# Later spreads of the decay tiles, the norm's passes at other places of VectorE's program, and score products in halves

### What does this kernel compute?

```python
def step(h, inp):
    a_t, gb_t, c_t, x_t = inp
    h = a_t[:, :, None, None] * h + x_t[..., None] * gb_t[:, :, None, :]
    y = jnp.einsum('bhpn,bhn->bhp', h, c_t) + D[None, :, None] * x_t
    return (h, y)
...
y = ys.transpose(1, 0, 2, 3) * jax.nn.silu(z)
return jnp.einsum('bsk,dk->bsd', y.reshape(b, s, D_INNER), W_out)
...
xn = _layernorm(x, axis=-1)
x = x + _L0_attn_ref(xn, ...) + _L0_ffn_ref(xn, ...)
```

### What does the change do?

The spreads of decay tiles 3 and 4 and of the second tile of exponentials (`spread_ecum(1)`) move from the end of `tail` to the start of `main`; together with tiles 5 and 6 they now wait for the first score product of the chunk, where tiles 5 and 6 waited for an earlier transposition. GpSimd's mask of tile 3 moves behind the turn as well. On VectorE, the statistics of the four batches stand in two groups, two and two, instead of four groups; the four Newton passes (`refine`) stand late in the fifth group instead of in the middle of the sixth; the normalization of two batches each stands in the middle of groups six and seven. ScalarE's part of the norm comes one group earlier. Each matmul of a score product is split into two that make 64 output rows each, and a semaphore increment stands ahead of each call.

```diff
@@ -257,7 +257,7 @@
         rot_mm, head_ok = count("rot_mm", 4 * NG), count("head_ok", 4 * NG)
         mask_ok, cb_mm, exp_ok, s_mul = count("mask_ok", 2 * NG), count("cb_mm", 2 * NG), count("exp_ok", 2 * NG), count("s_mul", 2 * NG)
 
-        pool_step, dve_step, sp_step = sem("pool_step"), sem("dve_step"), sem("sp_step")
+        pool_step, dve_step, sp_step, pe_step = sem("pool_step"), sem("dve_step"), sem("sp_step"), sem("pe_step")
         y_mm, t1_ok, yc_ok = count("y_mm", 2 * NG), count("t1_ok", 2 * NG), count("yc_ok", 2 * NG)
         cum_out, ecum_out = count("cum_out", 1, 16), count("ecum_out", 1, 16)
         ld_in = [count(f"ld_in{k}", len(range(k, 2 * NG, LD_SLOTS)), 16) for k in range(LD_SLOTS)]
@@ -336,10 +336,12 @@
                 sp.dma_start(ecum[:, g % 2, :], src).then_inc(e_in[g % 2].sem, 16)
 
             def main(it, pre):
-                sp.wait_ge(hm_mm.sem, hm_mm.at(it, 1))
+                sp.wait_ge(cb_mm.sem, cb_mm.at(it, 1))
                 sp.sem_inc(sp_step, 1)
-                for n in range(LD_SLOTS - 1, LD_SLOTS + 1):
+                for n in range(3, LD_SLOTS + 1):
                     spread_cum(n)
+                    if n == 4:
+                        spread_ecum(1)
                 for b in range(2):
                     sp.wait_ge(stored[b].sem, stored[b].at(it, 0))
                     sp.sem_inc(sp_step, 1)
@@ -380,11 +382,6 @@
                 sp.wait_ge(yc_ok.sem, yc_ok.at(it, 2 * NG))
                 sp.sem_inc(sp_step, 1)
                 spread_ecum(0)
-                for k in range(3, LD_SLOTS - 1):
-                    spread_cum(k)
-                sp.wait_ge(share.sem, share.at(n, 1))
-                sp.sem_inc(sp_step, 1)
-                spread_ecum(1)
 
             def tail(it, outs, pre):
                 if not outs:
@@ -473,7 +470,7 @@
                 for g in range(NG):
                     if g:
                         finish(it, g - 1)
-                    for n in (2 * g + 4, 2 * g + 5):
+                    for n in range(2 * g + 4 if g else 3, 2 * g + 6):
                         if n <= 2 * NG:
                             bar(it, n)
                     pool.wait_ge(y_mm.sem, y_mm.at(it, 2 * g + 2))
@@ -503,7 +500,7 @@
                     for b in range(2, NB):
                         offset(it, b)
                 if pre:
-                    for n in range(1, 4):
+                    for n in range(1, 3):
                         bar(it + 1, n)
             loop(pool, main, tail)
 
@@ -599,7 +596,7 @@
                     if g + 1 < NG:
                         exp_diff(it, 2 * g + 3)
                         sigmoid(it, g + 1)
-                    if g == NG - 4 and pre:
+                    if g == NG - 5 and pre:
                         norm(it + 1)
                     act.wait_ge(f_mm.sem, f_mm.at(it, g + 1))
                     act.wait_ge(h_mm.sem, h_mm.at(it, g))
@@ -880,12 +877,11 @@
                         update_state(it, g - 1)
                     if g + 1 < NG:
                         head(it, g + 1, 0, 0)
-                        if 1 <= g <= NB and pre:
-                            statistics(it + 1, [g - 1])
-                        if g == NG - 3 and pre:
-                            refine(it + 1)
-                        if g == NG - 2 and pre:
-                            norm(it + 1, range(2, NB))
+                        if 1 <= g < 3 and pre:
+                            statistics(it + 1, range(2 * g - 2, 2 * g))
+                        if NG - 3 <= g < NG - 1 and pre:
+                            b = 2 * (g - NG + 3)
+                            norm(it + 1, range(b, b + 2))
                         head(it, g + 1, 0, 1)
                     elif pre:
                         low_half(it + 1, 0)
@@ -899,6 +895,8 @@
                         combine(it, g, 0)
                     if g + 1 < NG:
                         scale_x(it, g + 1)
+                        if g == NG - 4 and pre:
+                            refine(it + 1)
                         head(it, g + 1, 1, 1)
                     else:
                         if pre:
@@ -909,8 +907,6 @@
                     combine(it, g, 1)
                     if g + 1 < NG:
                         silu(it, g + 1)
-                    if g == NG - 3 and pre:
-                        norm(it + 1, range(0, 2))
 
             def out_sum(it, b):
                 dve.wait_ge(out_mm.sem, out_mm.at(it, b + 1))
@@ -1100,13 +1096,16 @@
                 if i == 0:
                     pe.wait_ge(head_ok.sem, head_ok.at(it, 4 * g + 4))
                     pe.wait_ge(ft_ok.sem, ft_ok.at(it, 1))
+                pe.sem_inc(pe_step, 1)
                 for b in range(2):
                     for q in range(2):
                         for j in range(2):
                             r = slice(DS * j, DS * j + DS)
                             tok = (2 * i + b) * T
-                            m = mm(cbank[j][:, (2 * q + b) * T:(2 * q + b + 1) * T], bh[r, g % 2, q, tok:tok + T],
-                                   ch[r, g % 2, q, tok:tok + T], start=True, stop=True, skip_group_check=True)
+                            for half in range(0, T, T // 2):
+                                m = mm(cbank[j][half:half + T // 2, (2 * q + b) * T:(2 * q + b + 1) * T],
+                                       bh[r, g % 2, q, tok + half:tok + half + T // 2], ch[r, g % 2, q, tok:tok + T],
+                                       start=True, stop=True, skip_group_check=True)
                 m.then_inc(cb_mm.sem, 1)
 
             def outputs(it, n):
```

### What did one profiled run look like?

One profiled execution on the slowest core, in us unless ns is written; L12 is line 12 of the kernel. 1 busy time (PEld: TensorE's weight loads), 2 busy tenths in 40 slices (PEclk: granted clock), 3 DMA queues, 4 the chain that ended last, 5 costly groups with the idle time before them and its releaser, 6 DMA issues.

```text
span 4641.1 us, 122269 instructions
## 1 busy us (share of the span) xinstructions
PE 4460.1 (96%) x42688; PEld 2830.2 (61%) x42688; DVE 3891.3 (84%) x6715; ACT 3168.5 (68%) x7496; POOL 1965.6 (42%) x1676
## 2 busy tenths in 40 slices
PE   1999999999999999999999999999999999999999
PEld 0566666666666666666666666666666666666665
DVE  6788888888888888888888888888888888888886
ACT  3677667666776777676767676766767666767675
POOL 3444344433444444444444444434444334444344
PEclk9999999999999999999999999999999999999999
DMA  4233322333223333223333233332233332233321
GB/s 128 78 118 105 95 75 89 120 111 97 90 70 113 118 106 98 79 81 120 117 98 98 69 100 120 111 98 86 75 113 118 102 97 76 88 120 112 97 92 66
DMA packets 364020, 457.24 MB, mean 99 GB/s; under 512 B 15268, under 2 KB 277668, under 8 KB 362916
## 3 DMA queue, kind: packets, MB, share of 16 engines
q1 hardware_dynamic: 363622, 450.86, 30.6%
HBM read 413.05 MB, written 37.75 MB: 97 GB/s over the span
## 4 chain that ended last, share of the span: by engine, by line
PE 86%; DVE 8%; issue 4%; SPq 1%; DMA 0%; DVEq 0%; ACT 0%; POOL 0%; ACTq 0%
PE bank L1080 29%; PE bank L1108 11%; PE bank L1128 6%; PE bank L1136 6%; PE bank L1249 5%; PE bank L1242 5%; PE bank L1241 5%; PE bank L1228 5%; PE bank L1177 5%; PE bank L1143 3%; PE bank L1151 2%; DVE arena L815 1%; DVE ld L842 1%; DVE x_lo L805 1%; PE bank L1089 1%
## 5 line engine op out<-in xcount | busy, mean ns | idle before, releaser
L542 ACT ACTIVATE ld<-ld,gw 128x128 f32<-128x128 f32 x3072 | 935.7, 389 | 7.3 <-issue 4.1
L1080 PE MATMUL bank<-x_hi,w_hi 128*128 128x512 f16 x2304 | 878.0, 381 | 17.1 <-DVE x_lo L805 11.7
L1080 PE MATMUL bank<-x_lo,w_hi 128*128 128x512 f16 x2304 | 875.5, 380 | 0.0
L1080 PE MATMUL bank<-x_hi,w_lo 128*128 128x512 f16 x2304 | 875.4, 380 | 0.0
L484 POOL TENSOR_TENSOR state<-state,dec 128x256 f32<-128x256 f32 x256 | 162.1, 633 | 1378.9 <-PE bank L1136 1356.2
L842 DVE TENSOR_TENSOR ld<-bank,ld 128x512 f32<-128x512 f32 x768 | 492.3, 682 | 169.8 <-PE bank L1108 167.9
L1108 PE MATMUL bank<-arena 64*128 64x128 f32 x8192 | 595.5, 285 | 19.5 <-issue 19.3
L1108 PEld LDWEIGHTS bank<-arena 64*128 64x128 f32 x8192 | 498.0, 187 | 117.0 <-issue 84.7
L557 ACT ACTIVATE sig<-bank,scales 128x512 f32<-128x512 f32 x256 | 175.9, 687 | 533.2 <-PE bank L1080 533.2
L469 POOL TENSOR_SCALAR_AFFINE_SELECT ld<-ld 128x1024 f32<-128x1024 f32 x384 | 420.1, 1103 | 224.1 <-DMA ld<-cum_all 224.1
L491 POOL TENSOR_TENSOR res<-res,bout_bc 128x512 f32<-128x512 f32 x128 | 178.3, 1393 | 756.1 <-DMA res<-in_u_dram 756.1
(11 more groups left out here) (164 smaller groups left out, 8998.5 us busy)
## 6 DMA issues: line engine op xcount, KB each, us to landing
ld<-cum_all SPq DMA_DIRECT2D x384, 512.0 KB, 5.0
ecum<-ecum_all SPq DMA_DIRECT2D x256, 256.0 KB
arena<-cum_all SPq DMA_DIRECT2D x128, 512.0 KB, 4.5
xn<-in_u_dram SPq DMA_DIRECT2D x32, 1024.0 KB, 6.8
res<-in_u_dram SPq DMA_DIRECT2D x128, 256.0 KB, 3.2
out_dram<-res SPq DMA_DIRECT2D x128, 256.0 KB, 2.1
arena<-in_w_in_dram SPq DMA_DIRECT2D x4, 1216.0 KB, 9.0
wo<-in_w_out_dram SPq DMA_DIRECT2D x1, 2048.0 KB
```

The source lines that it names most:

```text
L542: e = nc.scalar.activation(v, v, ACT.Exp, bias=gw[:, 2 * i + b, h:h + 1])
L1080: m = mm(bank[:, :], w[:, k, c0:c0 + P], x[:, k, :], start=(k == 0 and i == 0), stop=(k == KD - 1 and i == 2))
```

### How long did it take before?

| | |
|---|---|
| time, median of three | 4645.53 us (4643.86 to 4654.0) |
| profiled execution: time, span | 4642.94 us, 4641.1 us |
| granted TensorE clock | 0.996 |
| busy: TensorE, VectorE, ScalarE, GpSimd | 96%, 84%, 68%, 42% |
| chain of waits: TensorE, VectorE, issue | 86%, 8%, 4% |
| score products, L1108, 64x128 weights | 8192 matmuls, 595.5 us busy, mean 285 ns |
| decays applied, L1128, 128x32 weights | 8192 matmuls, 329.9 us busy in two groups, mean 279 ns; 16 of them stand in the timeline as 0.64 us |
| state read, L1136, 64x32 weights | 8192 matmuls, 328.0 us busy, mean 275 ns |
| a decay tile, 512 KB: issue to landing | 5.0 us |
| the input chunk, 1024 KB: issue to landing | 6.8 us |

### What happened to the run time?

Change in run time: -1.4%.

The changed kernel takes 4580.83 us (median of four, 4580.58 to 4584.15); the kernel before took 4644.69 us in four runs (4640.71 to 4654.0). The ratio is 0.9857, with a 95% interval from 0.9843 to 0.9871: 63.9 us or 1.4% faster.

A forecast was written before the change was run, and what follows sets the result against it. TensorE, busy for 96% of the span, was taken to bound the kernel. 4645 - 31 - 20 + 19 = 4613 us, stated as 4618 us; range 4575 to 4685 us.

The forecast's parts named there:

- the Newton passes: Sixth group, between two heads: moving the four passes gives back 1.2 us and loses 0.2 us a turn, 31 us less.
- the score products: TensorE, 512 products of 1.09 us: in halves four quadrants can work side by side, 0.04 us less each, 20 us.
- the later spreads: Start of each turn: tiles 3 and 4 land at about 2259.5, exponential ends near the sigmoid's start; 0.6 us a turn, +19 us.
- The feared slowness of 64-column weight loads: Score products: loads in one row half can't overlap, 0.15 us more each (77 us), about 4690 us; slower got 0.23.

### Why the prediction had the direction right and half of the size

The forecast was 4618 us, 27 us less than before, from three terms: -31 us for the Newton passes, -20 us for the score products and +19 us for the later spreads (their sum is -32 us; 5 us were added without a reason). Measured were 4580.83 us, -63.9 us. The two gains were found and sized a little low, at 37 and 28 us; the third term came to about nothing, as a gain of 24 us that it left out met the loss that it foresaw.

**The main cause is the place of the norm's four Newton passes.** With them and the rest of the norm moved alone the kernel took 4606.22 us, 39 us less than the kernel before. In the old place they ran beside GpSimd's long operations and took 3.96 us together, 1.0 to 1.3 us for most of them; the head behind them and then the scores came late, and TensorE stood still 1.1 us in the sixth group of every turn (34.8 us in 31 waits). The last three passes in the kernel before, with GpSimd's operations beside them and TensorE's wait behind them:

```profile
2320.56 1.32 DVE L788 SCALAR_TENSOR_TENSOR nt<-mv,pc,nt 128x4 f32<-128x4 f32 x1
2320.59 1.28 POOL L461 TENSOR_TENSOR arena<-arena,gate 128x512 f32<-128x512 f32 x1
2321.82 2.14 POOL L469 TENSOR_SCALAR_AFFINE_SELECT ld<-ld 128x1024 f32<-128x1024 f32 x2
2321.92 1.02 DVE L791 TENSOR_SCALAR nt<-nt 128x4 f32<-128x4 f32 x1
2322.97 1.00 DVE L793 TENSOR_TENSOR nt<-nt 128x4 f32<-128x4 f32 x1
...
2328.39 0.64 PE L1128 MATMUL bank<-arena 128*32 128x128 f32 x16 [1.12 <-DVE arena L842]
```

The passes end with GpSimd's operations (2321.88 and 2321.87, 2323.97 and 2323.96). In the new place, where GpSimd has nothing to do, they take 0.15 to 0.22 us each. The prediction named this mechanism and counted 1.2 us given back and 0.2 us lost again; it is 1.19 us and no loss (36.9 us in 31 turns). No run shortened the passes in their old place, so place and length are not separated; but 0.75 us would fit there by an estimate from the trace of the changed kernel, in which VectorE waits 1.41 us for TensorE between the same two heads of the fifth group. The Trainium skill, on the page "SBUF — State Buffer", section "SBUF: two separate sides", states that a VectorE operation with two inputs in SBUF, or in a 2-port mode, and a GpSimd operation that reads SBUF take a shared pair of ports in turn, each for its whole length. By that rule passes on four columns last as long as what they wait for, and the trace agrees: 1.32 us beside GpSimd's operation of 1.28 us, 0.22 us without it.

**The score products in halves** gave 0.055 us each; alone they made the kernel 23.9 us faster. The prediction said 0.04 us and -20 us, an estimate between no gain and the closer spacing of the 32-column products. It came out a little low: 1.09 us became 1.04 us with twice the instructions. Halves and increment were tried only together, and what is saved between the instructions is not shown. The feared slowness of 64-column weight loads (+0.15 us each) did not come. The Trainium skill's page "TensorEngine Tiling (Array Packing)", section "Tiling Modes", lists 64x128 weights as two tiles and 64x64 as four; here twice the tiles with twice the matmuls gave 5% and not a factor, as the trace shows.

**The step that failed is the third: what the later spreads do to the turn.** The prediction looked only at what they would make late, and put +19 us for the sigmoid and the input chunk. With the later spreads alone the kernel became 5.4 us faster. The loss that was foreseen is there, and by another way than was thought: the exponential of tile 3 did wait 1.27 us, and the sigmoid's slack swallowed it; the input chunk, said to land "just as its statistics begin", landed 1.76 us after that, and TensorE loses 0.81 us a turn behind it in the changed kernel, 25 us. What was missed is a gain of the same size. In the kernel before, TensorE stood still ahead of the first score product of most turns, by up to 2.04 us and 21 us in all. Another 3.3 us came in two of these turns right behind the stall: the granted clock fell to 0.50 there, and in one of them the score product took 1.64 us instead of 1.09 us. The stall was in view, as 0.93 us of "issue" ahead of the very score product that the prediction used, and the prediction passed over it. It comes from the spreads that the change moves: their 1.3 MB kept the DMA engines full when the first packet of instructions for the turn was due (104% of their time between 39 and 40 us after the last state read, 16% in the changed kernel), and the packet came at 40 to 42 us in most turns instead of 39.6 us. With these spreads moved alone the stall was gone in every turn; with the halves alone it stayed at 22.7 us; and idle traffic of 2.3 MB put into the changed kernel at the same place brought a stall of 2.0 to 5.4 us to 24 of 31 turns. Idle traffic of 1.3 MB, as much as the spreads, did not bring it: the engines were down to 60% when the packet was due.

So the gains add to about 89 us (37 + 28 + 24), and 25 us of them are given back by the late input chunk. With the statistics one group later in the changed kernel 12.8 us of these came back. For the rest, that run's trace shows VectorE's accumulations slowed from 1.06 to 1.94 us beside masks that GpSimd does late; this was not separated by a run of its own.

A sign of the same stall stands in the times themselves: four runs of the kernel before lie 13.3 us apart, four of the kernel after 3.6 us, and ten with the later spreads alone 4.3 us.

### What carries over to other kernels?

An idle time marked "issue" right at a loop's turn is a cost to be explained like any other: look in the DMA view for the instruction packets, and keep large transfers from filling the engines when they are due. Very short VectorE operations in a chain belong where GpSimd is idle; here their length was that of GpSimd's operations beside them. When transfers are moved past a turn, add up the bytes now ahead of each later load, and ask of each reader in program order when it stands.

### What did the runs show of the hardware that was not expected?

- Instruction packets (`q8 instruction`) suffer from the kernel's own transfers. A packet that came 2.5 us late held TensorE for 2.04 us, and with idle traffic one that came at 45.3 us, 5.7 us late, held it for 5.1 us.
- With the increment and the halves, 32 matmuls of 64x64 weights start within 1.04 us, 33 ns apart, and this is not slower than 16 of 64x128 in 1.09 us.
- Four VectorE passes over 128x4 elements took 3.96 us or 0.75 us in the same kernel's work, by what GpSimd did beside them.
- A stall can cost more than its length. After one of 2.04 us the granted clock was 0.50 for 3 us, and the turn lost 1.6 us more.
